# Mamba scan beside two attentions: odd steps take B by broadcast DMA and their product from GpSimd; the next element's preparation moves beside the memory layer

### What is the reference?

```python
def _mamba_dir(xi, z, conv_w, conv_b, xproj_w, dtproj_w, dtproj_b, A_log, Dp):
    xc = jax.nn.silu(_causal_dwconv(xi, conv_w, conv_b))
    x_dbl = jnp.einsum('bld,ed->ble', xc, xproj_w)
    dt = x_dbl[..., :DT_RANK]
    Bm = x_dbl[..., DT_RANK:DT_RANK + D_STATE]
    Cm = x_dbl[..., DT_RANK + D_STATE:]
    delta = jax.nn.softplus(jnp.einsum('blr,dr->bld', dt, dtproj_w) + dtproj_b)
    A = -jnp.exp(A_log)
    def step(h, inp):
        xt, dlt, bt, ct = inp
        h = jnp.exp(dlt[:, :, None] * A) * h + (dlt * xt)[:, :, None] * bt[:, None, :]
        return (h, jnp.einsum('bdn,bn->bd', h, ct))
...
    y = ys.transpose(1, 0, 2) + Dp * xc
    return y * jax.nn.silu(z)
...
y = 0.5 * y_f + 0.5 * y_b[:, ::-1]
```

### Which lines change?

In the scan, odd steps no longer use TensorE for B. The rows of B are now stored in DRAM beside those of C, a DMA broadcasts one to 128 partitions, and GpSimd multiplies it by `du` into the step's `work` slice, where VectorE's scan then works in place. Even steps are as before, with one PSUM bank instead of two; the bank that comes free holds the decay of odd steps. The B ring in SBUF has three slices. The preparation in `last` gets all its nominal times raised by 70, which lays it beside the memory layer (nominal 84 to 132) instead of the streamed experts (7.4 to 73). Some nominal times inside the preparation, the memory layer and the experts shift a little, and the move of the turned gates to SBUF goes from ahead of the activation of tile `TURN + 1` to half a step ahead of it. The diff, cut to what matters:

```diff
@@ -104,7 +104,7 @@
     PS = [BANKS[:, i, :] for i in range(8)]
     ident = W("ident")
     ident_b = WBF("ident_b")
-    c_dram = nc.dram_tensor("c_rows", [2, NS, SEQ], F32, kind="Internal").ap()
+    bc_dram = nc.dram_tensor("bc_rows", [2, 2 * NS, SEQ], F32, kind="Internal").ap()
     bias_dram = nc.dram_tensor("bias_line", [H, 1024], F32, kind="Internal").ap()
 
     tiles = "p (j d) -> p j d"
...
@@ -461,7 +461,7 @@
         pieces.normed, pieces.ready = normed, ready
         return pieces
 
-    def mamba_pre(st, fetch):
+    def mamba_pre(st, fetch, delay=0.0):
 
         PRE = 13.5
         zs, xc, delta, du, bcs = M_KEPT
...
@@ -487,9 +487,9 @@
             for d in range(2):
                 yield 33.0 + 8.0 * d
                 sp.wait_ge(crows, d + 1)
-                sp.dma_start(c_dram[d], rows_bc[NS:2 * NS, d, :]).then_inc(cput, 16)
+                sp.dma_start(bc_dram[d], rows_bc[:, d, :]).then_inc(rows_put, 16)
             yield 52.0
-            sp.wait_ge(cput, 32)
+            sp.wait_ge(rows_put, 32)
 
         def tensor(pe):
             yield from inner.tensor(pe)
...
@@ -633,26 +633,38 @@
                 link(V.tensor_tensor(soft[:, d, :, :], soft[:, d, :, :], xi[:, d, :, 0:SEQ], ALU.add))
                 V.tensor_tensor(delta[:, d, :, :], delta[:, d, :, :], soft[:, d, :, :], ALU.add).then_inc(dd, 1)
 
+        def delayed(program):
+
+            def late(engine):
+                for t in program(engine):
+                    yield t + delay
+
+            return late
+
         pieces = Pieces()
         pieces.engines = ("sync",)
-        pieces.sync, pieces.tensor, pieces.scalar, pieces.gpsimd, pieces.vector = sync, tensor, scalar, gpsimd, vector
+        pieces.sync, pieces.tensor, pieces.scalar, pieces.gpsimd, pieces.vector = map(
+            delayed, (sync, tensor, scalar, gpsimd, vector))
         return pieces
 
     def mamba_scan(st, dest, START, STEP):
 
         STEPS = 2 * ND * NS
-        RD, RW, RC, LATE = 4, 6, 3, 2
+        RW, RB, RC, LATE = 6, 3, 3, 2
         TAIL = START + STEP * STEPS
         zs, xc, delta, du, bcs = M_KEPT
         ysum = du[:, 0, :, :]
         work = st.sb("work", [P, RW, SEQ])
-        own = st.sb("decay", [P, RD - 2, SEQ])
-        decay = [own[:, i, :] for i in range(RD - 2)] + [XNM[:, :, :].rearrange("p j d -> p (j d)"), XTM[:, :]]
-        c_all = st.sb("c_all", [P, RC, SEQ])
-        b_cast, dec, drv, scn, rd, acc = (st.sem(n) for n in ("b_cast", "dec", "drv", "scn", "multiplied", "acc"))
+        b_all, c_all = st.sb("b_all", [P, RB, SEQ]), st.sb("c_all", [P, RC, SEQ])
+        SUM, DRIVE, OUT = PS[0], PS[1], PS[1]
+        b_cast, dec, scn, rd, acc = (st.sem(n) for n in ("b_cast", "dec", "scn", "multiplied", "acc"))
+        drv = st.sem("drv_even"), st.sem("drv_odd")
         yev, emptied, ych, outp = (st.sem(n) for n in ("yev", "emptied", "ych", "outp"))
-        c_ld = [st.sem(f"c_ld{i}") for i in range(RC)]
-        SUM, DRIVE, OUT = PS[0], (PS[1], PS[2]), PS[1]
+        b_ld, c_ld = ([st.sem(f"{n}_ld{i}") for i in range(k)] for n, k in (("b", RB), ("c", RC)))
+
+        def decay(m):
+
+            return PS[2] if m % 2 else (XNM[:, :, :].rearrange("p j d -> p (j d)"), XTM[:, :])[m // 2 % 2]
 
         def step(i):
 
...
@@ -663,24 +675,31 @@
             return START + STEP * s
 
         def sync(sp):
+            def row(which, m):
+                d, _, n = step(m)
+                r = bc_dram[d, which * NS + n:which * NS + n + 1, :]
+                return bass.AP(r.tensor, r.offset, [[0, P], [1, SEQ]])
+
             for m in range(STEPS):
-                d, _, n = step(m)
-                yield at(m - 3)
+                yield at(m - 4)
+                if m % 2:
+                    k = m // 2
+                    if k >= RB:
+                        sp.wait_ge(drv[1], k - RB + 1)
+                    sp.dma_start(b_all[:, k % RB, :], row(0, m)).then_inc(b_ld[k % RB], 16)
                 if m >= RC:
                     sp.wait_ge(rd, m - RC + 1)
-                row = c_dram[d, n:n + 1, :]
-                src = bass.AP(row.tensor, row.offset, [[0, P], [1, SEQ]])
-                sp.dma_start(c_all[:, m % RC, :], src).then_inc(c_ld[m % RC], 16)
+                sp.dma_start(c_all[:, m % RC, :], row(1, m)).then_inc(c_ld[m % RC], 16)
 
         def tensor(pe):
             for s in range(STEPS + LATE):
-                if s < STEPS:
+                if s < STEPS and s % 2 == 0:
                     d, _, n = step(s)
                     yield at(s) - 1.0
                     if s >= 2:
                         pe.wait_ge(scn, s - 1)
                     row = WBF("pick", 96)[:, n:n + 1]
-                    nc.tensor.matmul(DRIVE[s % 2], bc(row, [96, P]), bcs[:, d, :], start=True, stop=True).then_inc(b_cast, 1)
+                    nc.tensor.matmul(DRIVE, bc(row, [96, P]), bcs[:, d, :], start=True, stop=True).then_inc(b_cast, 1)
                 m = s - LATE
                 if m >= 0:
                     n = m % NS
...
@@ -700,14 +719,24 @@
         def scalar(act):
             for m in range(STEPS):
                 d, t, n = step(m)
-                yield at(m - 2) + 0.3 * STEP
-                if m >= RD:
-                    act.wait_ge(scn, m - RD + 1)
+                yield at(m - 1) + 0.2 * STEP
+                held = 2 if m % 2 else 4
+                if m >= held:
+                    act.wait_ge(scn, m - held + 1)
                 a = (d * ND + t) * NS + n
-                nc.scalar.activation(decay[m % RD], delta[:, d, t, :], ACT.Exp, scale=W("A")[:, a:a + 1]).then_inc(dec, 1)
+                nc.scalar.activation(decay(m), delta[:, d, t, :], ACT.Exp, scale=W("A")[:, a:a + 1]).then_inc(dec, 1)
 
         def gpsimd(pool):
             for m in range(STEPS):
+                s = m + 1
+                if s % 2:
+                    d, t, _ = step(s)
+                    k = s // 2
+                    yield at(m) + 0.2 * STEP
+                    pool.wait_ge(b_ld[k % RB], 16 * (k // RB + 1))
+                    if s >= RW:
+                        pool.wait_ge(acc, s - RW + 1)
+                    nc.gpsimd.tensor_tensor(work[:, s % RW, :], b_all[:, k % RB, :], du[:, d, t, :], ALU.mult).then_inc(drv[1], 1)
                 yield at(m) + 0.9 * STEP
                 pool.wait_ge(scn, m + 1)
                 pool.wait_ge(c_ld[m % RC], 16 * (m // RC + 1))
...
@@ -734,17 +763,18 @@
             for s in range(STEPS):
                 d, t, n = step(s)
                 yield at(s)
-                dve.wait_ge(b_cast, s + 1)
-                V.tensor_tensor(DRIVE[s % 2], DRIVE[s % 2], du[:, d, t, :], ALU.mult).then_inc(drv, 1)
+                if s % 2 == 0:
+                    dve.wait_ge(b_cast, s // 2 + 1)
+                    V.tensor_tensor(DRIVE, DRIVE, du[:, d, t, :], ALU.mult).then_inc(drv[0], 1)
                 if s >= NS and n == LATE:
                     yield at(s) + 0.2 * STEP
                     flush(s // NS - 1)
                 yield at(s) + 0.5 * STEP
-                dve.wait_ge(drv, s + 1)
+                dve.wait_ge(drv[s % 2], s // 2 + 1)
                 dve.wait_ge(dec, s + 1)
-                if s >= RW:
+                if s >= RW and s % 2 == 0:
                     dve.wait_ge(acc, s - RW + 1)
-                V.tensor_tensor_scan(work[:, s % RW, :], decay[s % RD], DRIVE[s % 2], 0.0,
+                V.tensor_tensor_scan(work[:, s % RW, :], decay(s), work[:, s % RW, :] if s % 2 else DRIVE, 0.0,
                                      ALU.mult, ALU.add).then_inc(scn, 1)
             yield TAIL + STEP * LATE + 1.0
             flush(2 * ND - 1)
...
@@ -858,8 +888,6 @@
             gate.exponents(act)
             for i in range(n):
                 yield at + 0.2 + step * i + 1.0
-                if i == TURN + 1:
-                    gate.move(act, UP[slot["turn", 0] % 2])
                 if not both:
                     act.wait_ge(hid, i + 1)
                     if i >= 3:
...
@@ -870,6 +898,9 @@
                     if i >= 2:
                         act.wait_ge(gated, i - 1)
                     nc.scalar.activation(s1[:, i % 2, :], UP[slot["up", i] % 2], ACT.Silu, bias=b_up[:, i:i + 1]).then_inc(acted, 1)
+                if i == TURN:
+                    yield at + 0.2 + step * (i + 0.5) + 0.4
+                    gate.move(act, UP[slot["turn", 0] % 2])
 
         def vector(dve):
             V = nc.vector
...
@@ -991,6 +1022,7 @@
                     total(g - 1)
             yield G0 + STEP * NG
             total(NG - 1)
+            yield G0 + STEP * NG + 1.4
             pe.wait_ge(yev, 1)
             for j in range(NJ):
                 last = nc.tensor.matmul(VB[:, j * D:(j + 1) * D], yt[:, j * P:(j + 1) * P], W("o4"), start=True, stop=True)
...
@@ -2137,7 +2169,7 @@
             release_stale()
 
         with Stage("last", last=True, at_end=store) as st:
-            streams = [mamba_pre(st, lambda: one(xs, b + 2))] if pre_next else []
```

(15 more changed lines are left out.)

### What did one profiled run look like?

One profiled execution on the slowest core, in us unless ns is written; L12 is line 12 of the kernel. 1 busy time (PEld: TensorE's weight loads), 2 busy tenths in 40 slices (PEclk: granted clock), 3 DMA queues, 4 the chain that ended last, 5 costly groups with the idle time before them and its releaser, 6 DMA issues. The chain is left out here.

```text
span 5852.3 us, 66174 instructions
## 1 busy us (share of the span) xinstructions
PE 4549.0 (78%) x20516; PEld 2163.4 (37%) x20516; DVE 3845.6 (66%) x8884; ACT 2735.1 (47%) x5086; POOL 1114.1 (19%) x1324
## 2 busy tenths in 40 slices
PE   5687786977779776787777878788786877879777
PEld 2243243432444224442244422444234432344334
DVE  5867855679455885558855587556875568556554
ACT  2364452645436444364443544435454454426443
POOL 2412310033110420104201042010420114101100
PEclk8898887988889888898888987888887988889678
DMA  3211210112101110012100121001210012101000
GB/s 122 79 46 44 64 45 3 51 47 63 37 3 51 63 53 31 16 44 65 58 19 22 41 65 54 19 28 38 67 53 15 34 40 67 55 5 51 1 26 6
DMA packets 113278, 247.72 MB, mean 42 GB/s; under 512 B 12096, under 2 KB 20800, under 8 KB 112880
## 3 DMA queue, kind: packets, MB, share of 16 engines
q1 hardware_dynamic: 112896, 243.17, 13.2%
HBM read 240.44 MB, written 2.69 MB: 42 GB/s over the span
## 5 line engine op out<-in xcount | busy, mean ns | idle before, releaser
L714 POOL TENSOR_TENSOR heads_work<-heads_work,heads_c_all 128x512 f32<-128x512 f32 x384 | 493.4, 1285 | 801.4 <-DVE heads_work L747 801.1
L1426 ACT ACTIVATE heads_prob<-BANKS 128x512 f32<-128x512 f32 (+3 forms) x768 | 384.4, 517 | 313.3 <-PE BANKS L1323 309.1
L691 PE MATMUL BANKS<-heads_work,WF 128*128 128x512 f32 x768 | 485.3, 717 | 28.7 <-POOL heads_work L714 25.1
L738 DVE TENSOR_TENSOR BANKS<-BANKS,m_du 128x512 f32<-128x512 f32 x512 | 357.5, 698 | 175.0 <-PE BANKS L683 173.6
L205 POOL TENSOR_TENSOR rstd<-rstd,WF 128x4 f32<-128x4 f32 x24 | 24.1, 1006 | 1666.7 <-DVE rstd L223 1524.4
L1323 PE MATMUL BANKS<-heads_parts_kT,heads_parts_qT 64*128 64x512 bf16 (+3 forms) x768 | 246.9, 365 | 70.8 <-DVE heads_nmax L1450 35.6
L2065 DVE CUSTOM_DVE_ANT_0 attn_biased<-BANKS,attn_toep 128x512 f32<-128x512 f32 x384 | 262.2, 684 | 43.9 <-PE BANKS L1963 39.7
L683 PE MATMUL BANKS<-m_bcs,WB 96*128 96x512 bf16 x512 | 217.8, 428 | 87.7 <-DVE heads_work L747 51.3
L2044 ACT COPY attn_probt<-BANKS 128x512 f32<-128x512 f32 x384 | 223.5, 582 | 126.6 <-PE BANKS L1970 124.1
L2036 ACT ACTIVATE attn_prob<-attn_biased,attn_nmax 128x512 f32<-128x512 f32 x384 | 280.3, 730 | 1.1 <-DVE attn_nmax L2065 1.0
L1450 DVE CUSTOM_DVE_ANT_0 BANKS<-BANKS,WF 128x384 f32<-128x384 f32 (+3 forms) x512 | 243.5, 499 | 53.7 <-PE BANKS L1323 51.6
(11 more groups left out here) (916 smaller groups left out, 10478.6 us busy)
## 6 DMA issues: line engine op xcount, KB each, us to landing
heads_c_all<-c_rows SPq DMA_DIRECT2D x384, 256.0 KB, 3.1
attn_toep<-bias_line SPq DMA_DIRECT2D x96, 448.0 KB, 4.4
last_x_w<-in_w SPq DMA_DIRECT2D x48, 512.0 KB, 3.5
s_c_all<-c_rows SPq DMA_DIRECT2D x64, 256.0 KB, 3.2
yheads_c_all<-c_rows SPq DMA_DIRECT2D x64, 256.0 KB, 3.2
yattn_toep<-bias_line SPq DMA_DIRECT2D x16, 448.0 KB, 4.3
zattn_toep<-bias_line SPq DMA_DIRECT2D x16, 448.0 KB, 4.3
ylast_x_w<-in_w SPq DMA_DIRECT2D x8, 512.0 KB, 3.9
```

The source lines that it names most:

```text
L691: nc.tensor.matmul(SUM, ident, work[:, m % RW, :], start=(n == 0), stop=(n == NS - 1)).then_inc(acc, 1)
L714: nc.gpsimd.tensor_tensor(work[:, m % RW, :], work[:, m % RW, :], c_all[:, m % RC, :], ALU.mult).then_inc(rd, 1)
L738: V.tensor_tensor(DRIVE[s % 2], DRIVE[s % 2], du[:, d, t, :], ALU.mult).then_inc(drv, 1)
L1426: nc.scalar.activation(prob[:, i % PR, lo:hi], bank("T", i)[:, lo:hi], ACT.Exp).then_inc(exped, 1)
```

### How long did it take before?

| | |
|---|---|
| time, median of three | 5841.52 us (5830.48 to 5846.4) |
| profiled execution, its own time | 5854.07 us |
| its span | 5852.3 us |
| TensorE busy | 4549.0 us, 78% |
| VectorE busy | 3845.6 us, 66% |
| ScalarE busy | 2735.1 us, 47% |
| GpSimd busy | 1114.1 us, 19% |
| mean granted TensorE clock | 0.853 |

### What was expected?

VectorE was taken to set the pace beside the attentions, TensorE beside the experts. 5841.5 - 98 (scan stages) - 72 (moved preparation) + 2 (first scan) = 5674, put at 5690 us for queues blocking each other, range 5600 to 5810.

### Did it help?

Run time stayed within half a per cent, down by 0.37%.

The changed kernel takes 5826.98 us (median of 20 runs, 5817.05 to 5836.8), against 5847.03 us for the kernel before (20 runs, 5812.23 to 5885.31). The ratio is 0.9963, 95% interval 0.9949 to 0.9977: faster by 0.4%, where 5690 us were forecast, in a range of 5600 to 5810. The kernel before spreads over 73 us from run to run, the changed one over 20. The profiled execution has a span of 5827.0 us (5852.3 before).

A forecast was written before the change was run, and what follows sets the result against it.

The forecast's parts named there:

- What the preparation costs beside the experts: In the last layers: the next element's preparation adds 28 us beside the expert layer, where TensorE sets the pace.
- What it costs beside the memory layer: Preparation moved there: 30 us of VectorE work into 22 free lengthens it by 16; about 12 won, six times, -72 us.
- What 22 us less of VectorE bring to a scan stage: In each of seven scan stages beside the attentions: about 14 us of the 22 shorten the stage, -98 us in all.
- The lone first scan: The first scan, with no attention beside it, only trades VectorE's limit for GpSimd's: 0 to +4 us.
- The strongest way to be slower: Late odd products stall VectorE 32 us a stage and the memory layer stretches by 28 us: 5910 us; chance of slower 0.08.

### Why was the prediction wrong: work moved into a layer that loops through VectorE, and GpSimd's own time had no price in the sum?

The direction was right, the size was not: 5690 us were forecast (-157) and 5827 measured (-20, ratio 0.9963). The main cause is the move of the preparation for the next element's scan (norm, projection, convolution, delta) from beside the streamed experts to beside the memory layer. It was to win 72 us and costs: with the preparation put back beside the streamed experts and the new scan kept, the kernel took 5784.3 us, 43 us less than the changed one; with the move alone and the old scan it took 5865.3 us, 0.3% more than the kernel before (5853.4 beside it). The second cause is the price of GpSimd's product: without it the changed kernel took 5711.8 us. By the trace the move missed its forecast by 97 us (+25 for -72) and the scan stages missed theirs by 39 (-59 for -98). That the kernel became faster at all is owed to the scan; the forecast had counted on both halves.

**What the preparation costs beside the experts (forecast 28 us of TensorE's pace, freed in full): right.** The experts' part of an iteration fell by 33 us, from 107.0 to 73.6. The 28, read from the first activation on, left out about 5 us ahead of it.

**What it costs beside the memory layer (forecast 16 us): this step failed most.** It costs 38: from the experts' last sum to the gated experts the kernel took 67.3 us before and 104.8 after. I had taken VectorE's idle 22 us as room for 30 us of work. But that layer has eight rounds in which VectorE's product, scan and sum follow each other and take their inputs from TensorE and ScalarE, which in turn need what VectorE made. Before the change VectorE was busy 20.75 of the 26.60 us of these rounds, so only 6 of the 22 idle us lay in them. Three windows show this (us; busy us and number of instructions of PE, PEld, DVE, ACT and POOL; granted clock, DMA share, GB/s): the rounds before, then after, then (after) what comes ahead of them.

```profile
917.10:943.70 26.60, 17.78 (x45) 7.04 (x45) 20.75 (x24) 5.39 (x8) 0.00 (x0) 0.82 0.00 1
```

```profile
903.10:954.60 51.50, 28.83 (x57) 9.23 (x56) 35.82 (x38) 16.44 (x20) 4.68 (x2) 0.67 0.01 1
857.10:903.10 46.00, 22.85 (x88) 11.10 (x88) 36.40 (x91) 21.96 (x34) 5.67 (x7) 0.70 0.01 2
```

The eight rounds went from 26.60 to 51.50 us, with 15 us more of VectorE work, and VectorE's idle time in them rose from 6 to 16 us. The part ahead of them went from 32.50 to 46.00, with 18 us more of VectorE work, so 4 us of idle time were filled there. That VectorE is the pace here and not beside the experts is shown by one cut made in both places: leaving out 6.3 us of VectorE work of the preparation shortened this part by 5.6 us an iteration, and the last layers with the preparation beside the experts by 0.8 (one run each, read from the trace). The time of the whole kernel fell by 22 and by 16 us and doesn't separate the two, as it also holds what the scan stages vary with the clock.

Part of the waiting in the rounds is for ScalarE, which works through its own queue in order. In one iteration (timeline of ScalarE in the changed kernel: start, duration) the exponentials and logarithms of the preparation, with two table loads of 1.28 us, stand in a block from 914.35 to 922.8, and the round's `last_vrc` comes behind it; VectorE waited 4.28 us for it, the longest of its waits in this iteration's rounds:

```profile
916.30 1.28 ACT L565 ACT_TABLE_LOAD   x1
917.60 2.00 ACT L565 ACTIVATE m_du<-last_soft 128x1024 f32<-128x1024 f32 x2
919.62 1.28 ACT L568 ACT_TABLE_LOAD   x1
920.91 2.00 ACT L568 ACTIVATE last_soft<-m_du 128x1024 f32<-128x1024 f32 x2
922.82 0.67 ACT L1058 ACTIVATE last_vrc<-BANKS,WF 128x512 f32<-128x512 f32 x1
```

And a smaller part, 1.6 us in each of the six iterations, is GpSimd against VectorE. In the same iteration (timelines of both engines) the preparation's GpSimd product runs from 939.17 to 941.51, and the memory scan, which takes 1.22 us elsewhere, starts at 939.73 and takes 2.87: it ends 1.1 us after the product does, as if it had begun only then. One of the eight memory scans of each iteration is like this; in the kernel before none is (the scans of the six iterations, before and then after; min/median/max in ns):

```profile
L1085 DVE TENSOR_TENSOR_SCAN last_mem<-WF,last_heb x48: 1223/1224/1225, 917.8 to 4510.2; 128x512 f32<-128x512 f32 x48
```

```profile
L1117 DVE TENSOR_TENSOR_SCAN last_mem<-WF,last_heb x48: 1224/1224/2868, 903.8 to 4498.5; 128x512 f32<-128x512 f32 x48
```

```profile
939.17 2.34 POOL L583 TENSOR_TENSOR m_du<-m_delta,m_xc 128x1024 f32<-128x1024 f32 x1 [2.43 <-DVE m_delta L634]
```

```profile
939.73 2.87 DVE L1117 TENSOR_TENSOR_SCAN last_mem<-WF,last_heb 128x512 f32<-128x512 f32 x1
944.01 1.23 DVE L1117 TENSOR_TENSOR_SCAN last_mem<-WF,last_heb 128x512 f32<-128x512 f32 x1
```

The Trainium skill (SBUF — State Buffer, "SBUF: two separate sides") says that a VectorE instruction with two SBUF inputs and a GpSimd one that reads SBUF need the same pair of ports, and that the later one waits for the whole of the other. The trace agrees, with 2.87 against 1.23 us here.

**What 22 us less of VectorE bring to a scan stage (forecast 14 us; the other 8 were given up because VectorE is busy only 85% and because the odd scans depend on GpSimd's queue): the size and both reasons missed.** A stage became 8.4 us shorter, 284.6 to 276.2. With GpSimd's product left out it is 262.3, 22.3 less than before, so a saving of 22 us of VectorE, with 14 of TensorE, can shorten the stage by about as much; how much each of the two brought was not separated, and the stages before spread over 12 us. What ate it is GpSimd's own 41 us a stage, for which the sum had no term, as GpSimd would be busy only 143 of 270 us. It is not that the scan waits for the product: when the product was made into a slice that nobody reads, the kernel took 5832 us, as much as the changed one within 0.1%. GpSimd's time itself costs 14 us a stage, and three differences go with it; they overlap and can't be added up. First, some of VectorE's instructions between SBUF tensors wait for GpSimd's: with the product a cast of 128x16 takes 368 ns in the mean and up to 1219, without it 298, each of the 36 long casts of the changed kernel ended just behind a GpSimd product, and VectorE is busy 6 us longer in a stage for the same instructions. Second, at the end of the first attention GpSimd is busy 23.8 of 29.2 us; without the product this part is 4.8 us shorter. That its mask and C products wait there behind the product is likely and was not measured. Third, in the second attention's scores the mean granted clock is 0.90 with the product and 0.97 without (in parts of the 2.4 GHz level), which goes with 6 us less, TensorE being busy 71.5 and 65.5 us there. The product is not what lowers the clock by itself: the kernel before had 0.90 there without it, and with the unread product two of seven stages had 0.98. So the clock's share is no fixed price, and its cause is open.

**The lone first scan (forecast 0 to +4 us): +6.5.** With no attention beside it, GpSimd has three products of 1.27 us in two steps and sets the pace; without its B products the scan ended 16.6 us earlier, at 231.4 instead of 248.0.

**The strongest way to be slower** was put as odd products that come late and stall VectorE, with a memory layer stretched by all of the 28 us. The second half came true and more; the first did not, as VectorE waited 12.2 us for odd products in all six stages of the loop together.

Where a page bears on the choice: the Trainium skill (GPSIMD Engine Reference, "Engine selection") names VectorE for elementwise work and calls GpSimd about twice as slow on two inputs. The trace has 1.31 us against 0.70, so it agrees.

Left open: the stretch of the last layers is 3.6 us an iteration shorter than before when the new scan runs with the preparation at its old place. The small shifts of nominal times are in that kernel and may be the reason, but they were not tried by themselves. The two halves of the change (-1.3% and +0.3%) don't add up to -0.4%. Both halves contain these shifts, and the kernels with the old scan spread over 34 to 73 us from run to run; which of the two accounts for it was not separated.

### What carries over to other kernels?

An engine's idle time in a layer is room only if the layer doesn't pass through that engine in a loop: look at what each idle stretch waits for, and if the answer is an instruction that itself waited for this engine, new work adds its time, or nearly so (here 5.6 of 6.3 us). Price work moved to an idle GpSimd by what it does to its neighbours, its queue and the VectorE instructions between SBUF tensors, and not by its busy share; here 41 us of it cost 14 of the 22 us saved. When a change has two parts, time them apart: one of these won 1.3% and the other gave most of it back. And when stages of one kernel differ by 12 us with the granted clock, compare means over all of them, and say how far they spread.

### What did the runs show of the hardware?

A VectorE cast of 128x16 elements has a median of 206 ns and took up to 1219 ns while GpSimd ran 1.3 us products between SBUF tensors: 36 of 144 were long, and each ended 58 to 307 ns behind a GpSimd product; a memory scan with both inputs in SBUF took 2.87 us instead of 1.23 beside a GpSimd product. The Mamba scans, which have one of their inputs in PSUM, kept 1.21 to 1.22 us on average in every kernel, whichever of the two inputs that was. A decay written to PSUM by ScalarE was as good as one in SBUF: 692 ns for an exponential (718 to 721 into SBUF before), scans of 1215 ns. Two scan stages of one kernel, with the same work, took 144.2 us from the second norm on at a mean granted clock of 0.89 and 154.2 at 0.81, with VectorE busy 124 and 125 us.
